# Swapping the halves of rotated heads by transfers for three of ten projections

**Profile.** How to read it: one execution, slowest core, us unless ns; L and a number is a source line. 1 busy time by engine, 2 the same in 40 slices (tenths; PEclk the granted TensorE clock), 3 DMA queues, 4 the chain that set the end, 5 groups by cost and what they waited for, 6 DMA issues and landing times.

```text
span 922.2 us, 11474 instructions; the slowest of 8 cores (914.8 to 922.2 us)
## 1 busy us (share of the span) xinstructions
PE 803.2 (87%) x3936; PEld 411.5 (45%) x3936; DVE 562.9 (61%) x1702; ACT 330.9 (36%) x694; POOL 301.0 (33%) x231
## 2 busy tenths in 40 slices
PE   6889767777979999989999998887899989999966
PEld 3456335655657434344433333343344334434433
DVE  1776579999896563852343355667888433532555
ACT  2344644333330011013343362353455754323222
POOL 0002447777667571761000500301000014434310
PEclk9999889999989999999999999989999999999877
DMA  8100500000000500003000042133012000000200
GB/s 256 51 1 25 176 1 1 1 1 2 1 1 1 196 1 0 1 1 116 3 0 1 4 74 34 22 73 62 1 58 100 2 1 0 0 1 0 92 0 6
DMA packets 16628, 31.55 MB, mean 34 GB/s; under 512 B 4926, under 2 KB 13486, under 8 KB 15150
## 3 DMA queue, kind: packets, MB, share of 16 engines
q1 hardware_dynamic: 15802, 30.72, 11.9%
q0 software_dynamic: 768, 0.10, 0.1%
HBM read 28.91 MB, written 1.70 MB: 33 GB/s over the span
## 4 chain that ended last, share of the span: by engine, by line
PE 60%; DVE 21%; issue 8%; POOL 4%; ACT 4%; DMA 2%; SPq 0%; POOLq 0%; DVEq 0%; ACTq 0%
PE banks L1482 6%; PE banks L1497 5%; DVE work L918 4%; PE banks L2281 4%; DVE late_weights L2122 3%; PE banks L1918 3%; PE banks L2282 3%; PE banks L2325 3%; PE banks L1896 3%; PE banks L634 3%; PE banks L620 3%; PE banks L1877 3%; DVE work L980 2%; PE banks L700 2%; PE banks L1129 2%
## 5 line engine op out<-in xcount | busy, mean ns | idle before, releaser
L1028 POOL TENSOR_TENSOR work<-work 128x1024 f32<-128x1024 f32 x64 | 123.0, 1956 | 57.2 <-DVE work L984 48.8
L2122 DVE TENSOR_REDUCE late_weights<-banks 128x1 f32<-128x512 f32 (+3 forms) x192 | 94.9, 550 | 17.7 <-PE banks L1879 14.4
L1944 ACT ACTIVATE work<-banks 128x1024 f32<-128x1024 f32 (+3 forms) x96 | 73.7, 809 | 60.3 <-PE banks L1898 45.4
L918 DVE SCALAR_TENSOR_TENSOR work<-banks,work 128x1024 f32<-128x1024 f32 x64 | 76.8, 1214 | 20.0 <-PE banks L700 12.1
L1548 ACT ACTIVATE work<-banks,expert_weights 128x512 f32<-128x512 f32 x68 | 46.3, 686 | 91.4 <-PE banks L1482 91.3
L238 POOL TENSOR_TENSOR rstd<-variance_eps,constants 128x4 f32<-128x4 f32 (+1 forms) x17 | 17.0, 998 | 181.5 <-DVE variance_eps L222 181.5
L634 PE MATMUL banks<-constants,work 128*128 128x128 f32 x512 | 72.4, 289 | 3.7 <-DVE expert_weights L932 3.6
L700 PE MATMUL banks<-work 128*128 128x512 bf16 x128 | 41.4, 409 | 39.1 <-DVE work L918 38.3
L1482 PE MATMUL banks<-xT,expert_weights 128*128 128x512 f32 x136 | 74.4, 632 | 0.7 <-ACT work L1548 0.7
L634 PEld LDWEIGHTS banks<-constants,work 128*128 128x128 f32 x512 | 64.3, 150 | 20.0 <-issue 11.1
L2246 POOL DMA_DIRECT2D work<-late_weights x24 | 12.7, 534 | 180.5 <-DVE late_weights L2119 140.0
(11 more groups left out here) (343 smaller groups left out, 1533.3 us busy)
## 6 DMA issues: line engine op xcount, KB each, us to landing
expert_weights<-in_e_w SPq DMA_DIRECT2D x2, 2176.0 KB
late_weights<-in_t_tw SPq DMA_DIRECT2D x1, 2048.0 KB, 8.8
work<-split_q SPq DMA_DIRECT2D x32, 64.0 KB
expert_weights<-in_t_tw SPq DMA_DIRECT2D x1, 2048.0 KB, 9.1
work<-split_k SPq DMA_DIRECT2D x8, 192.0 KB
expert_weights<-in_e_wg SPq DMA_DIRECT2D x1, 1152.0 KB, 7.7
expert_weights<-in_e_wu SPq DMA_DIRECT2D x1, 1152.0 KB, 11.2
expert_weights<-in_e_wd SPq DMA_DIRECT2D x1, 1152.0 KB, 11.8
```

Of the source, the lines that this page charges most:

```text
L918: dve.scalar_tensor_tensor(out=weights, in0=net.pairs[(2, 0)[h % 2]][:, :], scalar=8.0, in1=weights, op0=ALU.is_gt, op1=ALU.mult).then_inc ...
L1028: pool.tensor_tensor(out=e, in0=bc(fx[:, h, :], 2, PKEYS), in1=bc(ed[:, PH + h, :], 1, PKEYS), op=ALU.mult).then_inc(net["p_pairs"], 1)
L1944: act.activation(self.e[:, n % 2, 2 * pair:2 * pair + 2, lo:GW], net.pairs[2 + pair][:, :].rearrange("p (q t) -> p q t", q=2)[:, :, lo:GW] ...
L2122: dve.reduce_max(self.m[:, r, 2 * it + half, h:h + 1], bank[:, 0:width], AX.X).then_inc(net["f_unit_read"], 1)
```

**Old kernel.**

- time, median of 3 runs: 923.48 us
- profiled execution: its own time, span of the slowest core: 923.98 us, 922.2 us
- spans of the 8 cores: 914.8 to 922.2 us
- granted TensorE clock, mean of a core: 0.953 to 0.959
- busy: TensorE, VectorE, ScalarE, GpSimd: 803.2, 562.9, 330.9, 301.0 us
- second projections (L1096), 40 matmuls of 128x512: 20.4 us busy
- GpSimd's additions (L1277), 20: 25.2 us busy, 29.6 us idle before them
- VectorE's multiplications (L1218, L1221), 20 each: 13.8 and 13.6 us busy

**Computes.**

```python
def _apply_rope(x, cos, sin):
    x1, x2 = jnp.split(x, 2, axis=-1)
    rot = jnp.concatenate([-x2, x1], axis=-1)
    return x * cos + rot * sin
...
def step(kv, inp):
    qi, ki, vi = inp
    scores = jnp.einsum('bhtd,bhsd->bhts', qi, ki) * mask
    o = jnp.einsum('bhts,bhsd->bhtd', scores, vi) + jnp.einsum('bhtd,bhde->bhte', qi * q_dec, kv)
    kv = blk_dec * kv + jnp.einsum('bhtd,bhte->bhde', ki * k_dec, vi)
    return (kv, o)
```

**Patch.** Projections p = 2, 4 and 6 of each group are no longer made with the swapped weights. Instead VectorE multiplies the first projection by the negated signed sines into a buffer `sent`, four transfers of 32 partitions each (SBUF to SBUF, issued by SyncE) write its halves in swapped places into `swapped`, and GpSimd adds that. Each of `sent` and `swapped` has two buffers. The transfers of group 0 are issued ahead of the weight loads of the next layer, and those of group 1 behind them. To free semaphores, VectorE's first state update waits for GpSimd's first addition instead of `l_cleared`, and two semaphores of the last layer (not shown) are merged into one.

```diff
--- before.py
+++ after.py
@@ -1045,6 +1045,7 @@
 
     ORDER = (8, 9, 0, 1, 2, 3, 4, 5, 6, 7)
     STATS, APPLY, FORTH, TURN = 1, 3, 6, 8
+    SENT = [10 * g + p for g in range(NG) for p in (2, 4, 6)]
 
     def __init__(self, net):
         self.net = net
@@ -1064,6 +1065,7 @@
         self.q = a.take(8, GW)
         self.k = a.take(2, GW)
         self.turned = a.take(2, GW)
+        self.sent, self.swapped = a.take(2, GW), a.take(2, GW)
         self.v, self.ktok = a.take(GT, 2 * P), a.take(GT, 2 * P)
         self.qd = a.take(2, 8, P)
         self.vd = a.take(2, 16, HD)
@@ -1092,8 +1094,10 @@
                     pe.wait_ge(net["l_rotated"], i - 1)
                 if p == 1:
                     pe.wait_ge(net["l_vk_copied"], 2 * g + 1)
-                pe.matmul(bank[4 + 2 * (p % 2)], w, xg, start=True, stop=True)
-                pe.matmul(bank[5 + 2 * (p % 2)], wr, xg, start=True, stop=True).then_inc(net["l_qk"], 1)
+                mm = pe.matmul(bank[4 + 2 * (p % 2)], w, xg, start=True, stop=True)
+                if i not in self.SENT:
+                    mm = pe.matmul(bank[5 + 2 * (p % 2)], wr, xg, start=True, stop=True)
+                mm.then_inc(net["l_qk"], 1)
                 if p == 0:
                     net.norm_pe_back(pe, n - 1)
                 if p == self.FORTH:
@@ -1129,6 +1133,20 @@
                 mm = pe.matmul(bank[g % 2], self.wo[:, c, :], self.o[:, c, :], start=(c == 0), stop=(c == 7))
             mm.then_inc(net["out_ready"], 1)
 
+    def swap(self, sp, g):
+
+        net = self.net
+        for m, i in enumerate(self.SENT):
+            if i // 10 != g:
+                continue
+            sp.wait_ge(net["l_rotated"], i + 1)
+            if m >= 2:
+                sp.wait_ge(net["l_summed"], self.SENT[m - 2] + 1)
+            for r in range(0, P, HD // 2):
+                other = r ^ (HD // 2)
+                sp.dma_start(self.swapped[r:r + HD // 2, m % 2, :], self.sent[other:other + HD // 2, m % 2, :]) \
+                  .then_inc(net[f"l_swapped{m % 2}"], 16)
+
     def turn_keys(self, pe, g):
 
         net = self.net
@@ -1216,6 +1234,14 @@
                 dve.wait_ge(net["l_qk"], i + 1)
                 dst = self.q[:, c, :] if c < 8 else self.k[:, c - 8, :]
                 dve.tensor_tensor(out=dst, in0=net.bank[b], in1=self.cos[:, pos:pos + GW], op=ALU.mult)
+                if i in self.SENT:
+                    m = self.SENT.index(i)
+                    if m >= 2:
+                        dve.wait_ge(net[f"l_swapped{m % 2}"], 64 * (m // 2))
+                    dve.scalar_tensor_tensor(out=self.sent[:, m % 2, :], in0=net.bank[b], scalar=-1.0,
+                                             in1=self.sin[:, pos:pos + GW], op0=ALU.mult, op1=ALU.mult) \
+                       .then_inc(net["l_rotated"], 1)
+                    continue
                 if i >= 2:
                     dve.wait_ge(net["l_summed"], i - 1)
                 dve.tensor_tensor(out=self.turned[:, p % 2, :], in0=net.bank[b + 1], in1=self.sin[:, pos:pos + GW],
@@ -1250,7 +1276,7 @@
             return
         new = self.state[:, (t + 1) % 2, :, :]
         if t == 0:
-            dve.wait_ge(net["l_cleared"], 1)
+            dve.wait_ge(net["l_summed"], 1)
         dve.wait_ge(net["l_added"], t + 1 - t // 8)
         added = net.bank[2].rearrange("p (c e) -> p c e", c=8)
         for half in range(2):
@@ -1267,14 +1293,21 @@
         net = self.net
         pool.wait_ge(net["w2_loaded"], 16 * 12)
         net.layer_start(pool, 2)
-        pool.memset(self.state, 0.0).then_inc(net["l_cleared"], 1)
+        pool.memset(self.state, 0.0)
         for g in range(NG):
             for p, c in enumerate(self.ORDER):
                 if p == 1:
                     net.norm_pool(pool, LN[2] + g - 1)
                 dst = self.q[:, c, :] if c < 8 else self.k[:, c - 8, :]
-                pool.wait_ge(net["l_rotated"], 10 * g + p + 1)
-                pool.tensor_tensor(out=dst, in0=dst, in1=self.turned[:, p % 2, :], op=ALU.add) \
+                i = 10 * g + p
+                other = self.turned[:, p % 2, :]
+                if i in self.SENT:
+                    m = self.SENT.index(i)
+                    pool.wait_ge(net[f"l_swapped{m % 2}"], 64 * (m // 2 + 1))
+                    other = self.swapped[:, m % 2, :]
+                else:
+                    pool.wait_ge(net["l_rotated"], i + 1)
+                pool.tensor_tensor(out=dst, in0=dst, in1=other, op=ALU.add) \
                     .then_inc(net["l_summed"], 1)
                 if p == 4:
                     self.decayed_values(pool, g * GT)
...
@@ -2829,9 +2862,11 @@
             sp.wait_ge(net["p_folded"], 3)
             for dst, src in loads2:
                 load(sp, "w2_loaded", dst, src)
+            light.swap(sp, 0)
             sp.wait_ge(net["out_ready"], LN[2])
             for dst, src in loads3:
                 load(sp, "w3_loaded", dst, src)
+            light.swap(sp, 1)
             sp.wait_ge(net["out_ready"], LN[3])
             for dst, src in loads7:
                 load(sp, "w7_loaded", dst, src)
```

More of the change, by code:

```diff
@@ L2702, in pe @@
                 pe.wait_ge(net["t_merged"], 3 + c // 2)
-            pe.wait_ge(net["t_act"], c + 1)
+            pe.wait_ge(net["t_activated"], NG + c + 1)
             mm = pe.matmul(bank[0][:, 0:OUT_W], self.m2[:, c * P:(c + 1) * P], self.u[:, c, :],
@@ L2726, in act @@
             act.activation(self.h[:, g, :], net.bank[6 + g], ACT.Relu, bias=self.gb1[:, 0:1],
-                           accum_out=self.hsum[:, g:g + 1]).then_inc(net["t_relu"], 1)
+                           accum_out=self.hsum[:, g:g + 1]).then_inc(net["t_activated"], 1)
         act.wait_ge(net["t_gates"], 1)
@@ L2734, in act @@
             act.activation(self.u[:, c, :], net.bank[4 + c][:, 0:OUT_W], ACT.Gelu_apprx_tanh,
-                           bias=self.mb1[:, c:c + 1]).then_inc(net["t_act"], 1)
+                           bias=self.mb1[:, c:c + 1]).then_inc(net["t_activated"], 1)
     def dve(self, dve, ch):
@@ L2750, in dve @@
                 ch.link(dve.tensor_scalar(self.xq, part, self.mine[:, 0:1], None, ALU.mult))
-        dve.wait_ge(net["t_relu"], NG)
+        dve.wait_ge(net["t_activated"], NG)
         dve.tensor_scalar(self.hrep, self.zeros, self.hsum[:, 0:1], self.hsum[:, 1:2], ALU.add, ALU.add) \
```

**After the run.** Slower: a run takes 0.69% more time than it did.

| | before | after |
|---|---|---|
| time, median | 922.83 us (4 runs) | 929.15 us (4 runs, 927.55 to 931.09) |
| ratio to before, 95% interval | | 1.0069, 1.0045 to 1.0094 |
| profiled execution: its own time, span of the slowest core | 923.98, 922.2 us | 931.09, 929.3 us |
| group 0, sum to sum (8 cores) | 59.32 to 59.34 us | 61.65 to 61.70 us |
| group 1, sum to sum (8 cores) | 63.03 to 63.07 us | 66.74 to 66.88 us on seven cores, 65.38 on one |

"Sum to sum" is the time from VectorE's residual sum at the start of a group of this layer (L204 in both kernels) to the next such sum, read from every core's timeline. The two groups together are 2.33 + 3.7 = 6.0 us longer on seven of eight cores. The loss lies in this layer.

The account below looks back on a forecast made before the run. It took GpSimd's fixed-order additions, held by swaps, to outweigh the TensorE cut: 2 x 2.1 = 4.2 us for two groups plus some 0.5 us for the queue, giving 928.2 us, range 924.3 to 933.0.

Parts of the forecast that it names:

- The most that can be gained is 6.1 us of TensorE work: Rotation stage, TensorE nearly the pace: six second projections of 1.02 us each are removed, at most 6.1 us gained.
- One swap: Between VectorE and GpSimd: four transfers, four issues of about 0.43 us, then about 2.2 us to landing, estimated 3.9 us.
- GpSimd has no gap after it: Group 0, decayed values begin at 323.5 us; 2.33 us for them and five additions of 1.24 follow unbroken, to 332.0.
- The delay is passed on: GpSimd's next products follow directly on the additions, so the group's delay of about 2.1 us carries on.
- Some 0.5 us for transfers that meet on the queue: Added to the two groups' 4.2 us: swap transfers meeting others on the queue cost some 0.5 us.
- The expert loads: Weight loads forecast to start some 15 us later, but still far ahead of their use.
- the walk: Group 0 followed swap by swap through GpSimd's additions: last addition at 332.0 us, group ending about 2.1 us later.

**Why the prediction was right, and where it fell short.**

The forecast was slower, 928.2 us against 923.48, a loss of 4.7 us. The medians moved by 929.15 - 922.83 = 6.3 us, ratio 1.0069 (1.0045 to 1.0094).

The main cause is the hold of GpSimd. It adds the ten projections of a group in a fixed order (p = 0 to 9), and the addition of the fifth (p = 4) now waits for its halves to be swapped by transfers. The swap takes 3.8 us from the rotated value to its landing, and behind that addition stand the decayed values, five more additions, and through the buffer of turned values VectorE and TensorE. The last addition of a group, which releases the scores of the second half of the heads, ends 2.3 to 2.6 us later. Three measurements show it. With all transfers made but not waited for, the time was that of before (ratio 1.0001). With the wait kept and the additions in another order, so that GpSimd works while a swap flies, it was too (1.0002). With only p = 4 swapped and the other projections as before, the loss was whole (1.0069). TensorE's work does not decide it: with the removed projections made again the ratio was 1.0077 (1.0047 to 1.0107), after a first measurement with runs from 928.23 to 938.71 us had given 1.0133 (1.0075 to 1.019).

- "The most that can be gained is 6.1 us of TensorE work", six projections of 1.02 us: neither the size nor the worth held. In the trace before, a projection is listed with 1.02 us, but the next one starts 0.86 us after it, so six are 5.2 us. They were nearly worthless here: three put back added 0.23 us to a group that GpSimd holds. Without the hold, three removed shortened group 0 by 0.58 us.
- One swap was estimated at 3.9 us from four issues of 0.43 and a landing of 2.2 us. It took 3.8 to 3.9 in group 0: three issues of 0.51 to 0.59 us, and then 2.0 us from the start of the fourth issue to its landing.
- The prediction followed group 0 through GpSimd's work and put the landing of p = 2 at 318.5 us, the end of p = 4's addition at 323.5 and that of the last addition at 332.0. They were 318.45, 323.3 and 332.26, with the 0.19 us by which the group starts later taken off. "GpSimd has no gap after it" did not hold: the last addition waited 0.50 us for VectorE. The delay had gone round through the buffer of turned values, VectorE and the projection of p = 9, which the prediction named but gave no time. So 2.33 us a group, not 2.1.
- "The delay is passed on" held: group 0 is 2.33 us longer from sum to sum, as its scores are later. The Trainium skill, "PSUM — Partial Sum Buffer", section "Engine vs sequencer instructions", calls GpSimd's queue strict first in, first out; GpSimd's timeline agrees, as it stood idle for 3.81 us ahead of the addition of p = 2 although p = 3 was ready after 2.3 us of it.
- "Some 0.5 us for transfers that meet on the queue" was too much. On the slowest core GpSimd waited 3.73 and 1.24 us for the swaps of p = 2 and 4 in group 1 against 3.81 and 1.10 in group 0, and 0.39 us for that of p = 6; the scores came 2.39 us later against 2.33. On the other cores the last addition came up to 2.6 us later. Where GpSimd waited for the swap of p = 6, one of its issues had taken 1.0 us or more in place of 0.51 to 0.59, and a 16 KB packet of the queue that the profile calls "instruction" had started within 0.3 us of that issue; that the one causes the other was not tested.
- The expert loads, put some 15 us later, started some 19 us later and cost nothing that shows: the next stretch took 76.5 to 76.6 us on seven cores as before.
- The term left out is TensorE's clock in group 1, the largest miss. After the projections it fell to half (1.2 GHz) for 3.4 us before and for 6.8 us after, on seven of eight cores, and those cores lost 3.7 us in that group; the eighth had 3.4 us of it as before, and lost 2.35. So the longer stretch costs some 1.4 us, and with it the sum is 2.33 + 2.35 + 1.4 = 6.1 of the measured 6.3.
- That 928.2 lies only 1 us from 929.15 is in part luck: with a fourth run the median before is 922.83 in place of 923.48 us, and the 0.5 us put down for the queue stood in for the 0.23 to 0.25 us a group by which the walk was short.

The long stretch at half clock goes mostly with the hold. Taking every core of every profile, group 1 had 6.8 us of it at one stretch on 22 of 32 cores where GpSimd was held (7 of 8 with six projections removed, 5 of 8 with only p = 4 swapped, 10 of 16 with all made), and on 1 of 24 where it was not (the kernel before, the one without the wait, the one with the other order). The hold costs time without any half clock too: with p = 4 swapped alone, two cores with no half clock in group 1 took 65.3 us, where without the wait such cores took 62.3. What decides between a long stretch, a short one and none is not settled: with all projections back and the hold in place, four cores of eight had none in one profile, and in the next every core had some.

**What to carry to other kernels.**

Here a transfer between two engines cost its latency, 3.8 us, and not its bytes, because its consumer works in a fixed order and had work queued behind it: look at what stands behind the waiting instruction, and put work that needs no transfer ahead of it. Work removed from an engine counts only as far as nothing else ends later; here 0.86 us of TensorE was worth 0.08 with GpSimd held and 0.19 without. When a new wait thins TensorE's work, read its granted clock behind that stretch before the sum is closed.

**What was not expected of the hardware.**

One swap that GpSimd waited 3.85 us for cost 2.5 us in group 0, as much as three.

An issue of SyncE can take 1.0 to 1.85 us in place of 0.51 to 0.59. In the 40 core profiles of kernels with three swaps a group this struck one of the 24 issues on 32 cores, always in group 1. On all 32 a 16 KB packet of the instruction queue started within 0.3 us of that issue; on the other 8 no such packet started within 4.5 us of any of the 24. That the one causes the other was not tested.

The long stretch at half clock (6.8 us instead of 3.4) lay at the same 2.15 us of idle TensorE as the short one; what differed was the 20 us ahead of it, 15.4 us busy instead of 19.85. Busy time alone does not tell it: at 18.1 us busy without the hold seven of eight cores had no half clock at all there, and at 17.8 us busy with the hold four had a long stretch and four none. The stretch of 6.8 us cost 1.3 us in group 1 without the hold (63.6 against 62.3 us) and 1.4 with p = 4 swapped alone (66.7 against 65.3). A core with no half clock in group 1 took 77.3 us over the next stretch where the others took 76.55 or less, so a part of what it had gained was given back.
